# Mixing of values as three products of rounded halves, with the low half of the transposed probabilities written by VectorE

### What does this kernel compute?

```python
h = layernorm(x)
kv = h @ latent_w + latent_b                              # b t l, l = 72; keys and values
q = einsum('btc,hcl->bhtl', h, Wd_w) + Wd_b[None, :, None, :]
scores = einsum('bhtl,bsl->bhts', q, kv) / sqrt(16)
attn = softmax(where(causal, scores, -inf), axis=-1)
y = einsum('bhts,bsl->bhtl', attn, kv)                    # the mixing of values
z = transpose(y, (0, 2, 1, 3)).reshape(b, t, 16 * 72)
x = x + z @ out_w + out_b
# ... then the WKV block, and the experts: silu(x @ wg) * (x @ wu) @ wd by token
```

### What does the change do?

`V` and `PT` each hold two fp32r halves. ScalarE's copy writes the high half of the transposed probabilities; a new VectorE step, `probs_lo`, subtracts it from the PSUM bank and writes the low half. `V` is split in the same way by two VectorE operations for each group of four batches. The mixing product is `mm3`: high x high, high x low, low x high, added up in PSUM. TensorE waits for both halves before the product and before it overwrites the bank. To make room in SBUF the mask is held for one head and read four times with a broadcast view, and the scratch tile `small` is cut.

```diff
@@ -250,7 +250,7 @@
...
         ident = sb("ident", [128, 128])
-        small = sb("small", [128, 1816])
+        small = sb("small", [128, 1606])
         xnTb = sb("xnTb", [128, 2, 2, 512], f32r)
@@ -269,13 +269,13 @@
...
         KT = [sb(f"KT{i}", [L, 512], fp32, s1) for i in range(2)]
-        V = [sb(f"V{i}", [128, GB, L], fp32, s1) for i in range(2)]
+        V = [sb(f"V{i}", [128, 2, GB, L], f32r, s1) for i in range(2)]
         qP = sb("qP", [128, NQ, 128 * NB], fp32, s1)
...
         EB = [sb(f"EB{i}", [128, 4, 128], fp32, s1) for i in range(3)]
-        PT = [sb(f"PT{i}", [128, 512], fp32, s1) for i in range(2)]
+        PT = [sb(f"PT{i}", [128, 2, 512], f32r, s1) for i in range(2)]
         ZT = [sb(f"ZT{i}", [L, 4, 128 * NB], fp32, s1) for i in range(2)]
-        maskr = sb("maskr", [128, 4, 128], f32r, s1)
+        maskr = sb("maskr", [128, 1, 128], f32r, s1)
         identr = sb("identr", [128, 128], f32r, s1)
@@ -333,12 +333,12 @@
...
         jio = piece(NT)
-        big = piece(NT * NE).rearrange("p (j e) -> p j e", e=NE)
-        big2 = piece(NT * NE).rearrange("p (j e) -> p j e", e=NE)
-        pl = piece(16 * NE).rearrange("p (n e) -> p n e", e=NE)
-        pj = piece(8 * NT).rearrange("p (n j) -> p n j", j=NT)
+        big = piece((NT - PHASES[0]) * NE).rearrange("p (j e) -> p j e", e=NE)
+        big2 = piece((NT - PHASES[0]) * NE).rearrange("p (j e) -> p j e", e=NE)
+        pl = piece(8 * NE).rearrange("p (n e) -> p n e", e=NE)
+        pj = piece(5 * NT).rearrange("p (n j) -> p n j", j=NT)
         nhalf = piece(4)
-        assert off[0] <= 1816
+        assert off[0] <= 1606
 
@@ -384,7 +384,8 @@
...
         s_S, s_max, s_exp, s_rcp, s_prob = sem("scores"), sem("row_max"), sem("exps"), sem("row_rcp"), sem("probs")
-        s_T, s_pt = sem("probs_transposed"), sem("pt_ready")
+        s_T, s_pt, s_ptlo = sem("probs_transposed"), sem("pt_ready"), sem("pt_lo_ready")
+        s_vhi = sem("values_hi")
         s_Y, s_z = sem("mixed"), sem("zt_ready")
@@ -662,7 +663,7 @@
...
                 pe.wait_ge(s_exp, 4 * (n - 1))
-                e.matmul(S[:, :], identr[:, :], maskr[:, :, :].rearrange("p a b -> p (a b)"), start=True, stop=False, skip_group_check=True)
+                e.matmul(S[:, :].rearrange("p (a b) -> p a b", a=4), identr[:, :], maskr[:, :, :].broadcast_to([128, 4, 128]), start=True, stop=False, skip_group_check=True)
                 if k:
@@ -676,6 +677,7 @@
...
                 pe.wait_ge(s_pt, n)
+                pe.wait_ge(s_ptlo, n)
                 for j in range(4):
@@ -684,10 +686,11 @@
...
                 pe.wait_ge(s_pt, n + 1)
+                pe.wait_ge(s_ptlo, n + 1)
                 pe.wait_ge(s_v, nth("vb", g))
...
                 pe.wait_ge(s_qt, H)
-                e.matmul(YB[0:L, :], V[g % 2][:, b % GB, :], PT[n % 2][:, :], start=True, stop=True).then_inc(s_Y, 1)
+                mm3(YB[0:L, :], lambda a: V[g % 2][:, a, b % GB, :], lambda a: PT[n % 2][:, a, :], True, True).then_inc(s_Y, 1)
 
@@ -765,6 +768,7 @@
...
                     pe.wait_ge(s_pt, NU)
+                    pe.wait_ge(s_ptlo, NU)
                 pe.wait_ge(s_silu, u - 1)
@@ -834,7 +838,7 @@
...
             ac.wait_ge(s_cpool, POOLC["mask"])
-            e.activation(maskr[:, :, :], mf, ACT.Copy).then_inc(s_cact, 1)
+            e.activation(maskr[:, :, :], mf[:, 0:1, :], ACT.Copy).then_inc(s_cact, 1)
             ac.wait_ge(s_cpool, POOLC["ut"])
@@ -903,7 +907,7 @@
...
                 ac.wait_ge(s_Y, n - 1)
-                e.activation(PT[n % 2][:, :], PTB[:, :], ACT.Copy).then_inc(s_pt, 1)
+                e.activation(PT[n % 2][:, 0, :], PTB[:, :], ACT.Copy).then_inc(s_pt, 1)
 
@@ -1106,7 +1110,15 @@
...
                     ve_.wait_ge(s_Y, last_of(g - 2))
-                e.tensor_copy(V[g % 2][:, :, :], TR[:, 0:GB * L].rearrange("p (b l) -> p b l", b=GB)).then_inc(s_v, 1)
+                src = TR[:, 0:GB * L].rearrange("p (b l) -> p b l", b=GB)
+                e.tensor_copy(V[g % 2][:, 0], src).then_inc(s_vhi, 1)
+                ve_.wait_ge(s_vhi, nth("vb", g))
+                sub_lo(V[g % 2][:, 1], src, V[g % 2][:, 0]).then_inc(s_v, 1)
+
+            def probs_lo(n):
+                ve_.wait_ge(s_pt, n + 1)
+                ve_.wait_ge(s_Y, n - 1)
+                sub_lo(PT[n % 2][:, 1, :], PTB[:, :], PT[n % 2][:, 0, :]).then_inc(s_ptlo, 1)
 
@@ -1355,6 +1367,8 @@
...
                     row_rcp(*a)
+                elif name == "T":
+                    probs_lo(*a)
                 elif name == "Y":
```

### Where does the old version spend its time?

The page is one execution under the profiler, slowest core; times in us unless marked ns, Lnnn a source line. Parts: engine busy times, 40 slices in busy tenths (PEclk is TensorE's granted clock), DMA queues, the critical chain, the costliest instruction groups (busy, mean ns, idle before and its releaser), DMA issues.

```text
span 618.3 us, 11028 instructions
## 1 busy us (share of the span) xinstructions
PE 542.1 (88%) x3728; PEld 477.8 (77%) x3728; DVE 401.9 (65%) x778; ACT 364.8 (59%) x993; POOL 345.0 (56%) x289
## 2 busy tenths in 40 slices
PE   1899879979999998999899684899889999999991
PEld 1787757867778877888676363899889999999991
DVE  3569576655788776646648635687647776786760
ACT  4387646745677755655564233557747776777650
POOL 3456566624773586723636633467265677666644
PEclk9999889979999999999999796899999999999996
DMA  7315343452355445534323466169598887988710
GB/s 206 142 43 91 63 83 61 64 63 72 55 111 95 66 59 66 100 73 69 64 63 91 126 216 198 4 169 256 149 297 201 231 223 212 233 224 214 170 36 1
DMA packets 54435, 76.63 MB, mean 124 GB/s; under 512 B 11305, under 2 KB 42794, under 8 KB 54122
## 3 DMA queue, kind: packets, MB, share of 16 engines
q1 hardware_dynamic: 43106, 63.91, 42.4%
q0 software_dynamic: 10384, 11.86, 9.8%
q10 hardware_dynamic: 888, 0.15, 0.2%
HBM read 50.21 MB, written 10.40 MB: 98 GB/s over the span
## 4 chain that ended last, share of the span: by engine, by line
PE 46%; POOL 14%; DMA 13%; issue 13%; DVE 8%; SPq 3%; ACT 2%; POOLq 0%; ACTq 0%; DVEq 0%
PE P L594 16%; PE PO L718 6%; DMA out<-Y,TK 6%; PE P L672 5%; PE P L690 5%; PE PO L594 5%; DMA zP<-ZT 3%; POOL EB L1451 3%; POOL xs L1494 3%; POOL cxa L1508 3%; PE P L680 3%; POOL out L1535 2%; SPq L518 2%; DMA qT<-qP 1%; PE P L665 1%
## 5 line engine op out<-in xcount | busy, mean ns | idle before, releaser
L594 PE MATMUL P<-GT,WF 128*128 128x256 f32 x1104 | 142.0, 286 | 4.8 <-DVE WF L1049 2.5
L594 PEld LDWEIGHTS P<-GT,WF 128*128 128x128 f32 x1104 | 136.3, 193 | 5.5 <-DVE WF L1049 3.0
L1451 POOL TENSOR_TENSOR EB<-EB,small 128x512 f32<-128x512 f32 x64 | 83.1, 1308 | 95.0 <-DVE small L1125 94.8
L901 ACT ACTIVATE EB<-P,small 128x128 f32<-128x128 f32 x256 | 90.3, 367 | 76.9 <-DVE small L1121 69.5
L1535 POOL DMA_INDIRECT out<-Y,TK x46 | 83.3, 1812 | 56.8 <-DMA out<-Y,TK 36.8
L718 PE MATMUL PO<-Ow,zP 128*128 128x256 f32 x270 | 70.7, 403 | 9.4 <-DMA zP<-ZT 9.4
L672 PEld LDWEIGHTS P<-KT,qT 72*128 72x128 f32 x512 | 68.1, 194 | 12.9 <-DMA qT<-qP 7.0
L690 PE MATMUL P<-PT,V 128*72 128x512 f32 x128 | 66.7, 602 | 8.2 <-ACT PT L906 6.1
L672 PE MATMUL P<-KT,qT 72*128 72x128 f32 x512 | 68.9, 278 | 5.5 <-DMA qT<-qP 4.8
L594 PE MATMUL PO<-WF,HR 128*128 128x256 f32 x552 | 70.1, 283 | 3.9 <-issue 3.9
L594 PEld LDWEIGHTS PO<-WF,HR 128*128 128x128 f32 x552 | 67.8, 192 | 4.3 <-issue 4.3
(11 more groups left out here) (176 smaller groups left out, 922.8 us busy)
## 6 DMA issues: line engine op xcount, KB each, us to landing
arena<-wf SPq DMA_DIRECT2D x33, 512.0 KB, 4.6
WR<-wf SPq DMA_DIRECT2D x33, 512.0 KB, 5.1
qT<-qP SPq DMA_DIRECT2D x63, 128.0 KB
zP<-ZT SPq DMA_DIRECT2D x80, 72.0 KB
zP<-ZT SPq DMA_DIRECT2D x80, 36.0 KB
X<-x SPq DMA_DIRECT2D x4, 512.0 KB, 6.0
cxa<-ctxin SPq DMA_DIRECT2D x4, 512.0 KB, 5.7
out<-X SPq DMA_DIRECT2D x3, 512.0 KB, 4.0
```

The costliest lines, as they stand in the source:

```text
L594: r = e.matmul(o, lt(a), rt_(b), start=start and n == 0, stop=stop and n == 2, skip_group_check=skip)
L901: e.activation(EB[i][:, j, :], S[:, 128 * j:128 * j + 128], ACT.Exp, bias=NM[i][:, j:j + 1], accum_out=SM[i][:, j:j + 1]).then_inc(s_exp, 1)
L1451: e.tensor_tensor(EB[i][:, :, :], EB[i][:, :, :], SM[i].unsqueeze(2).broadcast_to([128, 4, 128]), ALU.mult).then_inc(s_prob, 1)
```

### How long did it take before?

| | |
|---|---|
| time, median of 3 runs | 619.7 us (618.98 to 620.8) |
| the profiled execution | 619.9 us, span 618.3 us |
| TensorE (PE) busy | 542.1 us, 88% |
| VectorE (DVE) busy | 401.9 us, 65% |
| ScalarE (ACT) busy | 364.8 us, 59% |
| GpSimd (POOL) busy | 345.0 us, 56% |
| fp32 mixing product (L690), 128 records, two a unit | 66.7 us busy |
| copy of the transposed probabilities on ScalarE (L906), 64 | 38.7 us busy |
| TensorE (product or weight load) idle before L690 until that copy | 15.2 us, 9 times |
| chain that ended last, largest shares | PE 46%, POOL 14%, DMA 13%, issue 13%, DVE 8% |

### Faster or slower?

Run time went up by 5.8%.

The changed kernel takes 655.3 us (median of 10 runs, 651.7 to 660.2) against 620.8 us of the kernel before on the same chips (615.0 to 624.9): a ratio of 1.058, 95% interval 1.0535 to 1.063, 35 us slower. The forecast was 622 us, and the time lies outside its range.

A forecast was written before the change was run, and what follows sets the result against it. The prediction took in-order TensorE to set the pace from 150 to 300 us and to wait for others from 75 to 150 us. Sum: 619.7 - 8.5 + 10.5 = 621.7, about 622 us, range 612 to 633 us.

The forecast's parts named there:

- slower as the likeliest side: Whole kernel: chances given as slower 0.53, within 0.3% 0.14, faster 0.33.
- the term for the added work: VectorE's new subtraction before the mixing product: 0.7 us for about 15 units that have no slack, 10.5 us added.
- a longer way to the mixing product: Between ScalarE's copy and the mixing product: the subtraction adds 0.7 us, more than filling the gap before the weight load.
- scans, maxima and reciprocals behind the subtraction would wait for ScalarE too: VectorE's fixed order: work behind the subtraction now also waits for ScalarE's copy; no separate size given.
- The 15.2 us in 9 waits: TensorE's standing time for ScalarE's copy in the kernel before; in the 614 us case only these waits grow, by 6 us.
- the way to 614 us: Attention units: other TensorE work hides the subtraction, gain near its full 11.5 us, 614 us; chance of faster 0.33.
- TensorE's gain of 8.5 us: Mixing products, 0.18 us a unit: 5.4 us for 30 units at 150 to 300 us, 3.1 us for the other 34.
- TensorE sets the pace: Attention units from 150 to 300 us: TensorE is 98% busy, so the gain of 30 units counts in full, 5.4 us.
- Mask, values and buffer sizes change the time little: Mask view, V's split and buffer sizes: claimed to change the time little, with no term in the sum.

The follow-up runs named there:

- The substitute subtraction: Changed kernel with VectorE subtracting SBUF constants, same size, TensorE not waiting except in the last unit: 641.5 us without a wait, 663.2 us with the wait for ScalarE's copy.

### Why was the prediction wrong, and why the change costs 35 us?

The forecast was 622 us with slower as the likeliest side. The side was right; the size was not: 655.3 us, a ratio of 1.058 to the kernel before.

- **Main cause: VectorE's new step, the subtraction of the low half and the wait ahead of it, 3.5 to 4.5%.** With one fp32 product in both, the kernel with the step takes 656.3 us and without it 633.6 us, 22.7 us apart; with the three products the ratios to the kernel before are 1.058 and 1.013, some 28 us apart. By the trace VectorE stands 57 us, in 41 waits, for ScalarE's copy of the transposed probabilities, and everything behind it in its order starts late: waiting for it, GpSimd stands 35 us more than in the kernel before, ScalarE 25 us more and TensorE 17 us more. Of these, 13, 7 and none are there without the step too. VectorE's share of the chain that ended last is 20% with the step and 7% without.
- **Held and loaded both count.** A bare wait on VectorE at that place costs 11 us, a subtraction of the same size without a wait 9 us, and both together 31 us (660.4 us at the least, where the two prices add up to 653 us), each above the kernel without the step, though TensorE never waits for them (but in the last unit). The substitute subtraction was slower than the real one on average (0.84 to 0.88 us against 0.68 us), so its share is an upper one.
- **The failed step of the prediction: the term for the added work.** It took the step for a longer way to the mixing product, 0.7 us in about 15 units without slack, 10.5 us; the step costs 23 to 28 us. The loss does not need that way: with wait and work in place and TensorE free of them the kernel is as slow, 1.065 against 1.058. TensorE's direct waits for the low half are 11.2 us in the changed kernel, and what they add by themselves stays open. The sentence that scans, maxima and reciprocals behind the subtraction would wait for ScalarE too was right, but had no term in the sum. It is what the runs show in its place: a wait and a subtraction on VectorE that TensorE does not wait for cost 31 us by themselves. The 15.2 us in 9 waits, on which the way to 614 us was built, also count twice: 9.1 us in 6 waits are the weight load's and 6.1 us in 3 the product's of the same units, so TensorE stood 9.1 us in 6 places.
- **TensorE's gain of 8.5 us did not come.** The three products were counted at 0.69 us against 0.87 us for the fp32 one. In the traces, from the first start to the next product's, 0.69 us is the least, and the median is 0.77 us against 0.86 us: 0.09 us a unit and not 0.18, some 6 us in all. In the time not even that shows: without the step 1.013 (1.005 to 1.021) with three products and 1.016 (1.008 to 1.024) with one; with the step 1.058 (1.0535 to 1.063) and 1.052 (1.045 to 1.059). A share of 98% busy between 150 and 300 us was read as "TensorE sets the pace", and that was too much: a fourth product of 512 columns keeps TensorE 15 us longer in 64 units, and the kernel without the step goes from 1.013 to 1.023 (1.014 to 1.032) by it, some 6 us and not surely any. The shorter product also went with a lower granted clock: 0.929 to 0.941 with three products and 0.939 to 0.947 with one, each in four runs without the step. How much of the gain that took back was not separated.
- **"Mask, values and buffer sizes change the time little" was wrong.** The kernel before with the one-head mask view and the smaller scratch alone takes 635.1 against 621.0 us, 2.2% (1.6 to 2.9%). V's split adds nothing that shows: without its second operation the kernel is at 1.021, with it at 1.016. The instructions are the same, and those of VectorE and ScalarE have the same lengths. The first loss that lasts is a packing DMA that lands 10.2 instead of 7.9 us after its issue (9.4 to 10.0 us in four other kernels with the same view and scratch), and TensorE's waits for these DMAs grow from 9.4 to 16.0 us, half of the 13 us between the two traces. The granted clock from the first to the last unit is 0.94 where it was 0.96; at that first DMA it stood at 0.50 for 6.8 us where it had been 3.4 us. Why the DMAs land later stays open: the view and the places of the tiles were changed together, and there is one trace with the old ones.
- **The clock adds to stalls.** In the kernel without the step TensorE stood 3.5 us, from 189.7 to 193.2 us, waiting for a DMA of queries. These are rows of that stretch and of the two microseconds behind it (stretch, busy us of PE, PEld, DVE, ACT, POOL, granted clock, DMA share, GB/s):

```profile
190.00:192.00 2.00, 0.00 (x0) 0.00 (x0) 1.80 (x3) 1.80 (x5) 1.62 (x2) 1.00 0.58 62
192.00:194.00 2.00, 0.82 (x4) 0.82 (x5) 0.21 (x1) 0.58 (x2) 0.00 (x0) 0.50 0.65 205
194.00:196.00 2.00, 2.00 (x11) 2.00 (x11) 0.71 (x3) 0.00 (x0) 0.00 (x0) 0.50 0.82 234
```

  From 192 us on the granted clock is 0.50, the 1.2 GHz level, and the eight score records behind the stall take 2.07 us where they take 1.05 us at full clock. That agrees with the Trainium skill (TensorE: Matmul & The Clock Gate, "Part 1: The HAM clock gate"), by which the array is throttled by default and activity lifts that. The mean clock fell from 0.958 to 0.936 in the profiled executions. How much of the 35 us that is, and whether it only follows the stalls, is not shown. With the fourth product the kernel without the step had 0.943 to 0.952 and was no faster, but that product is 15 us of work itself; and among the runs of the kernel before on one chip, one at 0.950 took 624.2 us and one at 0.967 took 616.4 us.

The sum in ratios: about 0.01 to 0.02 of the 0.058 come with the mask view and the smaller scratch, and the rest, 0.035 to 0.045, with VectorE's step.

### What carries over to other kernels?

A step put on an engine with a fixed order can cost more than the waits for its own result show, here 23 to 28 us against 11.2 us: ask what its input waits for, and who stands behind it in that order; an engine with 35% idle time can still be the one that all others wait for. Price the wait alone, the work alone and both together, and book a saving on the engine with the highest busy share only in part unless the waits, too, end there. A change that "only makes room" is part of the change: time it alone.

### What had not been expected of the hardware

Cutting one scratch tile and reading a mask through a broadcast view, with no other difference, cost 2.2%: the operations of VectorE and ScalarE kept their lengths, the mask product on TensorE too (478 and 481 ns), and the packing DMA landed 2.3 us later. And a subtraction of 128x512 on two operands in SBUF took 875 ns on average, up to 3.8 us, where the one with one operand in PSUM took 684 ns, at most 693 ns. It was not slower as such: its median is 679 ns, and the 17 long ones each overlap an operation of GpSimd.
